# Loading the second bias ahead of an expert's weights, and counting a tile's second part earlier

## What was changed

SyncE issues b2's load, with its wait for the stored weights, right behind tile 3's rows and the bookkeeping after them, in front of expert 3's weights and the rows of tiles 4 to 7; before, it stood behind all of these. In ScalarE's program, the count of tile 2's second group of columns stands at the end of the opening, in front of tile 1's first high part; before, it stood behind that.

```diff
@@ sp_experts
             sp.wait_ge(w_parted, 4 * E - 2)
             sp.sem_inc(w_resident, 1)
             arrived(sp, 1)
+            sp.wait_ge(w_stored, 16 * 2 * (E - 1))
+            sp.dma_start(b2_all[:].rearrange("p e d -> p (e d)"),
+                         b2.rearrange("(o e) d -> o (e d)", o=1).broadcast_to([P, E * D])).then_inc(b2_loaded, 16)
             sp.wait_ge(transposed, GROUPS * NT)
             load_expert(sp, 3)
             sp.wait_ge(multiplied, GROUPS * NT)
             for s in range(4, XS):
                 take(sp, s, s, full_row)
-            sp.wait_ge(w_stored, 16 * 2 * (E - 1))
-            sp.dma_start(b2_all[:].rearrange("p e d -> p (e d)"),
-                         b2.rearrange("(o e) d -> o (e d)", o=1).broadcast_to([P, E * D])).then_inc(b2_loaded, 16)
             for e in range(2, E - 2):
                 arrived(sp, e)
                 load_expert(sp, e + 2)
@@ ScalarE, opening()
                 count(1, 1, 3)
                 sqrt_count(1, 1)
                 count(2, 2, 0)
+                count(2, 2, 1)
@@ ScalarE, step(t, u, i)
                 for g in range(GROUPS):
                     split_hi(t, u, g)
                     if is_static(t) and t == 1 and g == 0:
-                        count(2, 2, 1)
                         count(2, 2, 2)
```

## The computation

```python
def gnn(cur, adj):                       # N = 4096, D = 256
    mask = (adj > 0).astype(adj.dtype)
    head = mask / max(sqrt(sum(mask * mask, -1)), 1e-12)
    inc = adj + head
    return (inc @ cur) / sum(inc, -1)

def ffn(flat):                           # E = 8 experts, K = 2, F = 1024
    gates = softmax(flat @ router_w + router_b)
    comb = top2_normalised(gates)        # (tokens, E), two nonzero
    hidden = relu(einsum('td,edf->etf', flat, w1) + b1[:, None, :])
    eout = einsum('etf,efd->etd', hidden, w2) + b2[:, None, :]
    return einsum('te,etd->td', comb, eout)

x = x + gnn(layernorm(x), adj)
x = x + ffn(layernorm(x))
```

## Baseline

| | |
|---|---|
| time, median of 3 | 927.05 us |
| profiled execution: its own time / its span | 927.78 us / 925.9 us |
| TensorE (PE) busy | 879.9 us, 95% |
| VectorE (DVE) busy | 644.7 us, 70% |
| ScalarE (ACT) busy | 621.9 us, 67% |
| GpSimd (POOL) busy | 230.1 us, 25% |
| granted clock 540 to 550, 550 to 560, 560 to 570 us | 1.00, 0.66, 1.00 |
| DMA share in the same stretches | 1.07, 1.01, 1.04 |
| DMA, b2's rows (`b_all`), issue to landing | 5.2 us, 1024 KB |
| gate factors of tiles 0 and 1 ready | 548.77 us |
| ScalarE's count of 1024 columns (`mask`), mean | 1139 ns, and a readout of 0.19 us |

### One profiled run, no edit

One profiled execution on the slowest core, in us unless ns is written; L12 is line 12 of the kernel. 1 busy time (PEld: TensorE's weight loads), 2 busy tenths in 40 slices (PEclk: granted clock), 3 DMA queues, 4 the chain that ended last, 5 costly groups with the idle time before them and its releaser, 6 DMA issues.

```text
span 925.9 us, 22646 instructions
## 1 busy us (share of the span) xinstructions
PE 879.9 (95%) x6795; PEld 787.4 (85%) x6796; DVE 644.7 (70%) x1437; ACT 621.9 (67%) x1097; POOL 230.1 (25%) x189
## 2 busy tenths in 40 slices
PE   0799999999999999999999989999999999999994
PEld 0689899989899999898999878888888888888884
DVE  7978889889898898898989835554444444444442
ACT  6978777877786778677867584555665556655561
POOL 1000000412212304122123143643322233222332
PEclk9999999999999999999999999999999999999998
DMA  8684666586667765866656898355333333333362
GB/s 334 208 324 155 260 242 267 201 307 247 259 218 283 264 266 199 313 241 261 217 199 232 209 269 323 56 128 104 53 52 54 54 47 52 51 51 54 49 78 29
DMA packets 114205, 166.88 MB, mean 180 GB/s; under 512 B 62752, under 2 KB 102240, under 8 KB 106336
## 3 DMA queue, kind: packets, MB, share of 16 engines
q1 hardware_dynamic: 91568, 139.81, 44.6%
q0 software_dynamic: 13440, 18.36, 11.9%
q10 hardware_dynamic: 9136, 7.91, 2.6%
HBM read 112.13 MB, written 43.70 MB: 168 GB/s over the span
## 4 chain that ended last, share of the span: by engine, by line
PE 86%; SPq 4%; DVE 3%; DMA 2%; issue 2%; ACT 1%; POOL 0%; DVEq 0%; POOLq 0%; ACTq 0%
PE acc_ps L1479 23%; PE y_ps L548 19%; PE h_ps L529 18%; PE acc_ps L1484 12%; PE tr_ps L1464 11%; SPq L360 3%; PE lg_ps L1508 1%; DMA x_in<-in_x_dram 1%; ACT mask L909 1%; PE ep_ps L1499 1%; DVE cur L1130 1%; DMA expert_rows<-rows,slot_i 1%; SPq L362 1%; DVE inc_lo L1162 1%; DVE stats L1110 1%
## 5 line engine op out<-in xcount | busy, mean ns | idle before, releaser
L1479 PE MATMUL acc_ps<-cur,inc_hi 128*128 128x512 f32 x1024 | 367.5, 397 | 2.3 <-DVE inc_lo L1162 2.3
L1484 PE MATMUL acc_ps<-cur,inc_lo 128*128 128x256 f32 x1024 | 289.6, 288 | 0.5 <-DVE inc_lo L1162 0.4
L585 ACT ACTIVATE h_f<-h_ps,b_scaled,relu_scale 128x256 f32<-128x256 f32 x288 | 142.3, 560 | 152.7 <-PE h_ps L529 152.0
L1479 PEld LDWEIGHTS acc_ps<-cur,inc_hi 128*128 128x128 f32 x1024 | 192.4, 188 | 40.8 <-DVE inc_lo L1162 2.9
L921 ACT ACTIVATE inc_hi<-tr_ps 128x1024 fp32r<-128x1024 f32 x128 | 131.4, 1026 | 113.9 <-PE tr_ps L1464 113.2
L548 PE MATMUL y_ps<-w_resident,h_hl 128*128 x1728 | 197.0, 275 | 3.1 <-DVE xhl L641 3.1
L1484 PEld LDWEIGHTS acc_ps<-cur,inc_lo 128*128 128x128 f32 x1024 | 193.3, 189 | 2.5 <-DVE inc_lo L1162 1.0
L628 DVE TENSOR_TENSOR h_hl<-h_f,h_hl 128x1024 f16<-128x1024 f32 x72 | 88.1, 1225 | 153.6 <-ACT h_hl L594 153.6
L529 PE MATMUL h_ps<-x_t,w_resident 128*128 128x256 f16 x1728 | 194.5, 273 | 0.4 <-SPq L350 0.4
L548 PEld LDWEIGHTS y_ps<-w_resident,h_hl 128*128 128x128 f16 x1728 | 170.2, 99 | 24.3 <-issue 3.5
L1162 DVE TENSOR_TENSOR inc_lo<-tr_ps,inc_hi 128x1024 fp32r<-128x1024 f32 x128 | 155.9, 1218 | 48.2 <-ACT inc_hi L921 48.2
(11 more groups left out here) (161 smaller groups left out, 542.3 us busy)
## 6 DMA issues: line engine op xcount, KB each, us to landing
adj_tiles<-in_adj_dram SPq DMA_DIRECT2D x32, 2048.0 KB, 8.0
w_in<-in_L_ffn_w_dram SPq DMA_DIRECT2D x16, 1024.0 KB, 8.3
split_weights<-w_parts SPq DMA_DIRECT2D x14, 1024.0 KB, 5.8
w_resident<-split_weights SPq DMA_DIRECT2D x7, 2048.0 KB, 11.0
tok<-in_x_dram SPq DMA_DIRECT2D x32, 128.0 KB, 7.8
out_dram<-tok ACTq DMA_DIRECT2D x32, 128.0 KB, 1.8
rows<-token_inputs SPq DMA_DIRECT2D x7, 514.0 KB, 8.1
token_inputs<-xhl ACTq DMA_DIRECT2D x28, 128.0 KB, 1.9
```

Of the source, the lines that this page charges most:

```text
L585: nc.scalar.activation(h_f[:, f, :], h_ps[:, f, :], ACT.Relu, bias=b1s[:, bass.ds(e, 1), f], scale=ch[:, bass.ds(e, 1)]).then_inc(relu_rea ...
L1479: return nc.tensor.matmul(acc, inc_hi[:, g % 2, j * P:(j + 1) * P], cur[:, jc, :, :].rearrange("p h d -> p (h d)"), start=(jc == 0), stop= ...
L1484: return nc.tensor.matmul(acc[:, 0:D], inc_lo[:, g % 2, j * P:(j + 1) * P], cur[:, jc, 0, :], start=False, stop=False)
```

## On the chip

Change in run time: -0.48%.

The changed kernel takes 921.26 us, the median of four runs (921.11 to 922.64), against 926.81 us (926.09 to 927.71) of the kernel before beside it: 5.55 us less by the medians, a ratio of 0.9952 with a 95% interval of 0.9938 to 0.9967. The profiled execution has a span of 919.2 us against 925.9, which is 6.7 us less.

What follows compares the result with a forecast made beforehand. TensorE was taken as the limit in the expert stage and busy to the end; 3.11 + 2.66 + 0.35 = 6.1 us off 927.05 gives 920.9 us, range 919.6 to 923.8, faster 0.92.

Steps and rivals of the forecast that it cites:

- b2's late landing: Expert stage, before tile 1's second product: VectorE waits for b2's rows, TensorE idles 3.11 us; the earlier load removes this.
- The gap's second price, the lowered clock: Expert stage, tile 1's 48 products: 8.06 us instead of 5.40 after the idle time at clock 0.66; 2.66 us gained.
- the sum of 6.1 us: Whole kernel: 3.11 us idle time, 2.66 us slower products and 0.35 us in the opening, all on the path.
- the opening's gain: Opening, tile 2's second count moved into ScalarE's 1.81 us idle time: TensorE's wait behind eight transposes goes, 0.35 us.
- The fears: Tiles 8 to 10: b2 delays expert 3 and row transposes, TensorE waits at lowered clock; 929.5 us, slower 0.03.
- the forecast of 3 us: Rows of tiles 4 to 7: perhaps 3 us later by DMA, harmless as the first isn't multiplied before 566 us.
- no other gap in the expert stage: Expert stage: TensorE's products follow one another without a gap, except the 3.11 us idle time before tile 1's second product.

## Review

### Why the prediction was right, and which terms were off

**The main cause is b2's late landing, as forecast.** VectorE's combination of tile 0 needs b2's rows, and TensorE's second product of tile 1 has to wait until VectorE has read tile 0's. The prediction said that b2's rows, issued behind the rows of tiles 4 to 7, landed too late for this and left TensorE idle. With b2's load moved alone the kernel took 922.00 us instead of 926.79, the larger part of the whole change's gain, and TensorE's wait of 3.11 us before tile 1's second product was gone. With b2 moved only ahead of tile 7's rows it took 922.04 us. There b2 landed at about 550.0 us, VectorE still waited 1.20 us for it, and TensorE, free at 551 us, did not. What counts is that b2 lands early enough for the first combination, which TensorE needs at about 551 us, and not how far ahead it was put. The prediction let the combination start with the gate factors at 548.8 us. With b2 moved alone it started 0.83 us behind them, at 549.56 us, still in time.

**The gap's second price, the lowered clock, is real.** The prediction read the 2.66 us by which tile 1's 48 products exceeded 5.40 us as the price of the idle time. Stretches of 1 us of the kernel before show where they went, with the stretch first, its length and TensorE's busy time and count next, and the granted clock, the DMA share and the rate last:

```profile
core 0: us, PE busy (x) PEld busy (x) DVE busy (x) ACT busy (x) POOL busy (x), PEclk, DMA share, GB/s
...
551.00:552.00 1.00, 0.00 (x0) 0.00 (x0) 0.00 (x0) 1.00 (x2) 0.00 (x0) 1.00 1.04 426
552.00:553.00 1.00, 0.00 (x0) 0.00 (x0) 0.00 (x0) 1.00 (x4) 0.00 (x0) 0.83 0.99 401
553.00:554.00 1.00, 0.00 (x0) 0.00 (x0) 0.70 (x2) 0.97 (x3) 0.00 (x0) 0.50 1.00 418
...
558.00:559.00 1.00, 1.00 (x7) 0.71 (x5) 0.86 (x6) 0.00 (x0) 1.00 (x1) 0.50 1.00 426
559.00:560.00 1.00, 1.00 (x9) 0.79 (x8) 0.44 (x3) 0.00 (x0) 0.54 (x1) 0.76 1.02 409
560.00:561.00 1.00, 1.00 (x12) 0.90 (x10) 0.78 (x2) 0.00 (x0) 0.00 (x0) 1.00 1.05 367
```

TensorE stopped at 550.9 us and started tile 1's second product at 554.01 us; the clock fell to 0.50 of full speed, 1.2 of 2.4 GHz, while it stood idle, and stayed there through most of tile 1's products, seven of them per microsecond instead of twelve. The page "TensorE: Matmul & The Clock Gate" of the Trainium skill, section "What's actually happening", names these two levels and a gate that goes by how busy TensorE has been; the trace agrees, with 1.00 and 0.50 and the mixed stretches between them. With 24 unused products put into the wait and b2's load left late, tile 1's products took 5.40 and 5.41 us at a clock of 1.00 in two traces. The DMA engines were as full as before (a DMA share of 1.02 and 1.01 from 550 to 560 us, against 1.01), so the transfers didn't stretch the products. That the idle time did is shown by the mean granted clock of the timed executions. It was 0.993 or lower in 35 of 51 of the kernel before, in 1 of 22 with the wait filled, and in none of 21 without the gap.

**Its size is the term that was too large.** The prediction took the 2.66 us of one trace for the price in every execution. The price was 2.66 us behind an idle time of 3.11 us, 1.40 us behind 2.76 us with the count moved alone, and nothing behind 2.82 us when 12 extra products stood in front of the idle time. The kernel before kept a mean granted clock of 0.994 to 0.996 in 16 of its 51 executions, as the kernels without the gap do. Those 16 took 925.3 us on average, and the other 35 took 927.5 us. The profiled execution, 927.78 us at a mean clock of 0.992, was like those 35. Over all executions the mean granted clock was 0.9935 and 0.9931 in the two sets of the kernel before, and 0.9953 in both sets with the wait filled. The difference is about 1.7 to 2.1 us of full-speed time. In the trace of the kernel before, 0.7 us of what the clock lost fell into the idle time itself, where it costs nothing (0.17 and 0.50 in the stretches 552 to 554 us). Less that, the average price is about 1.0 to 1.4 us, an estimate from these numbers. In timed runs the 24 extra products gained 0.19% (0.04% to 0.35%) in the larger comparison, about 1.8 us, and 0.10% (-0.02% to 0.21%) in the smaller one. They can cost time themselves, as in one trace they held tile 1's products up by 0.8 us, so this gain doesn't measure the price exactly.

The section "What's actually happening" of the Trainium skill's page "TensorE: Matmul & The Clock Gate" says of a kernel's first products that the number at the lower clock differs from run to run of the same kernel. For this gap the timed executions of the kernel before agree, with mean clocks from 0.991 to 0.996.

The idle time was one trace's too. It follows b2's landing, and SyncE issued b2 at 546.22 to 549.16 us in the five traces that keep it late. Without extra products TensorE would have stood idle for 1.7 to 4.1 us in them, 2.9 us on average (an estimate, by VectorE's start of the combination). The 3.11 us of the prediction lie near that average. So the sum of 6.1 us was reached in the traces (6.7 us less span) and not in the times (5.55 us by the medians, 0.48% by the ratio with an interval of 0.33% to 0.62%, where the sum asked for 0.66%). The forecast of 920.9 us was 0.4 us below the measured 921.26 us, inside its range. Part of that closeness is luck, as the clock's price was too large and the opening's gain, next, too small.

**The opening was worth more than forecast.** The prediction took the 0.35 us that TensorE waited for the next low part as the whole gain of the moved count. Moved alone, the count shortened the way from tile 1's first transposes to the last product of the first stage from 481.07 to 480.24 us, 0.8 us. TensorE's rows of the kernel before:

```profile
53.06 1.03 PE L1464 MATMUL tr_ps<-ident,adj_tiles 128*128 128x128 f32 x8
...
57.38 1.03 PE L1464 MATMUL tr_ps<-ident,adj_tiles 128*128 128x128 f32 x8
...
61.19 1.04 PE L1464 MATMUL tr_ps<-ident,adj_tiles 128*128 128x128 f32 x8
```

From these eight transposes to the eight behind the wait there were 57.38 - 53.06 = 4.32 us, and in the changed kernel there are 56.97 - 53.31 = 3.66 us. The idle time that the trace lists counts from the recorded end of the transposes, but in the changed kernel, where nothing has to be waited for, the next product starts 0.24 us before that end (54.11 us against 53.31 + 1.04 = 54.35). The waiting product started 54.45 - 53.06 = 1.39 us behind the start of the transposes, and in the changed kernel it starts 54.11 - 53.31 = 0.80 us behind it. So 0.59 us went with the wait, and not 0.35. The products behind it took 0.07 us less, and the next group took 3.67 us instead of 3.81, another 0.14 us; the cause of these two stays open.

**The fears didn't come true.** The prediction named lost time at tiles 8 to 10, whose rows wait until the results of earlier tiles are scattered. SyncE issued tile 8's rows at 598.12 us instead of 603.47, 5.35 us sooner, and TensorE has no wait for rows at all in the changed kernel. b2's megabyte kept SyncE 3.2 us longer at tile 4's rows, near the forecast of 3 us, and that stayed off the path. The page "DMA: Bandwidth & Descriptors" of the Trainium skill, section "Queues, rings and completion order", says that descriptors of one issuing queue are taken up in ring order on each DMA engine; the traces agree, as the two transposes behind one more megabyte held SyncE for 8.24 us in the changed kernel and 8.37 us with b2 moved alone, against 4.15 to 5.85 us in the six traces without it.

**One part of the traces' difference isn't the change's.** The prediction said that TensorE had no other gap in the expert stage, but its first product there waited 0.40 us for SyncE in the kernel before, and doesn't after. It waited 0.37 us with b2 moved alone and 0.41 us with the count moved alone. It didn't wait in one of the two traces with 24 extra products, whose program is that of the kernel before up to that point, and waited 0.46 us in the other. So this differs from execution to execution.

### What to carry to other kernels

Read a small transfer's place in an issuing queue by when its first reader must have it: here 4 us earlier was as good as 20 us earlier. Price a gap of TensorE as its length and, as an uncertain extra, the slower products behind it, and take that extra from several traces and not from one. A change under 1 us in front of a stage whose length varies wasn't settled by ten timed runs. The distance between two fixed instructions of the traces told it to a tenth of a microsecond: 481.05 to 481.10 us in five traces with the count in its old place, 480.24 and 480.28 us in two with it moved.

### What the runs showed that I had not expected

Idle times of nearly the same length cost very different clock: 2.82 us cost nothing, 2.76 us cost 1.40 us, 3.11 us cost 2.66 us. With this gap in it the kernel before spread from 923.56 to 929.51 us over 28 runs, and the kernels without the gap from 921.41 to 924.09 us (b2 alone, 8 runs) and from 921.27 to 923.09 us (b2 in front of tile 7's rows, 9 runs). In a second set of 23 runs it spread from 923.26 to 929.87 us. The mean granted clock goes with the time: the 10 of the 51 executions at 0.995 or 0.996 took 923.26 to 926.07 us, and the 10 at 0.991 or 0.992 took 927.36 to 929.87 us. How much of this is the clock's and how much b2's landing, which lengthens the idle time as well, wasn't separated.
